# Two transformer layers in one software pipeline over 32 pairs, with another set-up order

**Profiler page.** The page is one execution under the profiler, slowest core; times in us unless marked ns, Lnnn a source line. Parts: engine busy times, 40 slices in busy tenths (PEclk is TensorE's granted clock), DMA queues, the critical chain, the costliest instruction groups (busy, mean ns, idle before and its releaser), DMA issues.

```text
span 1143.9 us, 25953 instructions
## 1 busy us (share of the span) xinstructions
PE 1079.8 (94%) x8682; PEld 921.4 (81%) x8682; DVE 761.0 (67%) x1329; ACT 589.6 (52%) x1950; POOL 444.4 (39%) x783
## 2 busy tenths in 40 slices
PE   5989999999999999999967899999999999999995
PEld 2788888888888888888844678888888888888884
DVE  4357666677666677666655457777777777777764
ACT  3266666876666876666863334433443333343331
POOL 3123434343434343434222324444444444444432
PEclk9989999999999999999987989999999999999997
DMA  7411110111110111110142511111111111111111
GB/s 225 163 39 53 49 58 23 60 60 58 41 57 23 60 60 58 41 57 25 43 125 90 216 38 57 56 55 55 55 55 46 55 45 48 36 49 51 57 37 56
DMA packets 44769, 72.43 MB, mean 63 GB/s; under 512 B 8624, under 2 KB 12816, under 8 KB 44720
## 3 DMA queue, kind: packets, MB, share of 16 engines
q1 hardware_dynamic: 44720, 71.80, 19.7%
HBM read 54.97 MB, written 16.79 MB: 63 GB/s over the span
## 4 chain that ended last, share of the span: by engine, by line
PE 91%; ACT 3%; DVE 2%; POOL 2%; issue 1%; DMA 1%; POOLq 0%; DVEq 0%; ACTq 0%; SPq 0%
PE bank L1262 22%; PE bank L1263 21%; PE bank L1264 21%; PE bank L1315 5%; PE bank L1305 3%; PE bank L1328 3%; PE bank L1257 3%; PE bank L1389 2%; PE bank L1344 2%; PE bank L1380 2%; ACT room L677 1%; PE bank L1362 1%; PE bank L1337 1%; PE bank L1369 1%; PE bank L1188 1%
## 5 line engine op out<-in xcount | busy, mean ns | idle before, releaser
L1262 PE MATMUL bank<-xt_hi,w_hi 128*128 128x256 f32 x768 | 226.0, 294 | 0.4 <-DVEq L883 0.4
L498 POOL TENSOR_SCALAR stat<-stat 128x1 f32<-128x1 f32 x128 | 34.6, 270 | 476.6 <-DVE stat L926 462.4
L1263 PE MATMUL bank<-xt_lo,w_hi 128*128 128x256 f32 x768 | 216.2, 281 | 0.0
L1264 PE MATMUL bank<-xt_hi,w_lo 128*128 128x256 f32 x768 | 215.6, 281 | 0.0
L669 ACT ACTIVATE prob<-prob,neg_max 128x128 f32<-128x128 f32 x512 | 199.3, 399 | 13.1 <-DVE neg_max L950 13.0
L688 ACT ACTIVATE th<-z_s 128x512 f32<-128x512 f32 x64 | 40.4, 631 | 249.5 <-POOL z_s L536 249.5
L1262 PE MATMUL bank<-w_hi,xt_hi 128*128 128x512 f32 x384 | 158.7, 413 | 0.0
L1263 PE MATMUL bank<-w_lo,xt_hi 128*128 128x512 f32 x384 | 151.5, 395 | 0.0
L1264 PE MATMUL bank<-w_hi,xt_lo 128*128 128x512 f32 x384 | 151.5, 395 | 0.0
L1262 PEld LDWEIGHTS bank<-xt_hi,w_hi 128*128 128x128 f32 x768 | 146.9, 191 | 3.4 <-issue 1.1
L1263 PEld LDWEIGHTS bank<-xt_lo,w_hi 128*128 128x128 f32 x768 | 146.3, 191 | 0.0
(11 more groups left out here) (116 smaller groups left out, 2234.5 us busy)
## 6 DMA issues: line engine op xcount, KB each, us to landing
x_in<-in_x_dram SPq DMA_DIRECT2D x32, 256.0 KB, 2.7
x_res<-in_x_dram SPq DMA_DIRECT2D x32, 256.0 KB, 2.9
between_layers<-x_res SPq DMA_DIRECT2D x32, 256.0 KB, 2.0
x_in<-between_layers SPq DMA_DIRECT2D x32, 256.0 KB, 2.8
x_res<-between_layers SPq DMA_DIRECT2D x32, 256.0 KB, 2.9
out_dram<-x_res SPq DMA_DIRECT2D x32, 256.0 KB, 3.1
prob<-in_L_cond_emb_w_dram SPq DMA_DIRECT2D x8, 512.0 KB, 7.3
prob<-in_L_cond_W_emb_dram SPq DMA_DIRECT2D x8, 512.0 KB, 6.9
```

The costliest lines, as they stand in the source:

```text
L1262: pe.matmul(o, hi, w_h, start=first, stop=False)
L1263: pe.matmul(o, hi, w_l, start=False, stop=False)
L1264: return pe.matmul(o, lo, w_h, start=False, stop=stop)
```

**Timings so far.**

- median of 3 runs: 1145.03 us (1142.34 to 1146.18)
- the profiled execution: 1145.71 us, span 1143.9 us
- TensorE matmul busy: 1079.8 us, 94%
- VectorE busy: 761.0 us, 67%
- ScalarE busy: 589.6 us, 52%
- GpSimd busy: 444.4 us, 39%
- share of the chain that ended last: TensorE 91%, ScalarE 3%, VectorE 2%, GpSimd 2%

**Reference program.**

```python
# layer 0
xn = layer_norm(x, norm_w, norm_b)
q = xn @ q_w + q_b;  k = xn @ k_w + k_b          # 16 heads
att = softmax(q k^T + (1 - mask) * -1e6)
v = (xn @ v_w + v_b) * mask
y = att v
# layer 1
q = softmax over a head's features (xn @ Wq + bq)        # 8 heads
k = softmax over tokens (xn @ Wk + bk + (1 - mask) * -1e6)
v = (xn @ Wv + bv) * mask
y = q (k^T v)
# both
scale, shift = split(silu(cond) @ emb_w + emb_b)         # cond: 32 x 1024, emb_w: 1024 x 1024
h = layer_norm(y, w2, b2) * (1 + scale) + shift
x = x + silu(h) @ out_w + out_b
```

**Patch.** One pipeline of 32 pairs replaces the two of 16. `Stage` counts run on over both layers; there is no `finished` signal and no drain. A step number i tells which parts are added. Layer 1's key and value weights are split in step G-2 (G = 16), its query weights in step G-1, its output weights in step G. Step G-1 (`step_mixed`) does layer 0's attention of its last pair beside layer 1's projections of its first. Both layers' embedding products are done in the start and in step 0. The bias product goes from four full 128-column matmuls per weight to four of 32 columns side by side, with a sum over the partitions. The order of the steps in the two loops stays.

```diff
@@ driver of every engine
-            step(at(0), None, None, None, 1)
-            weights()
-            step(at(1), at(0), None, None, 0)
-            film()
-            step(at(2), at(1), at(0), None, 1)
-            with eng.Fori(first, last + 1, 2 * GROUP) as k:
...
-            step(None, None, None, at(G) + (-1), 1)
+        def steps(eng, step, some):
+            for i in some:
+                step(i, pair(i + 2), pair(i + 1), pair(i), second(i - 1), (i + 1) % 2)
...
+        LOOPS = ((1, G - 4), (G + 2, 2 * G - 3))
@@ tensor
-                        for c in range(C):
-                            last = pe.matmul(bank[BANKS[l]["BIAS"][j]][:], norm_b_wide[:, c, :], raw[j][:, c],
-                                             start=(c == 0), stop=(c == C - 1))
-                        last.then_inc(S[l]["bias_pe"].sem, 1)
+            def bias_part(l, j, b):
+                claim(b, times(bias_act, TURN[l, j]))
+                pe.wait_ge(spread, l + 1)
+                pe.wait_ge(w_in[l][j], 32)
+                for c in range(C):
+                    last = pe.matmul(bank[b][32 * c:32 * (c + 1), :], norm_b_32[:, c, :], raw[l][j][c // 2][:, c % 2],
+                                     start=True, stop=True, tile_position=(0, 32 * c))
+                last.then_inc(bias_pe, 1)
+            def bias_sum(l, j, b, as_column):
...
+                if as_column:
+                    for c in range(C):
+                        last = pe.matmul(bank[b][:, c:c + 1], part[:, c * P:(c + 1) * P], ones_32nd[:, 0:1],
+                                         start=True, stop=True)
+                else:
+                    last = pe.matmul(bank[b][:], ones_32nd[:], part[:], start=True, stop=True)
+                last.then_inc(bias_sum_pe, 1)
...
+            def start():
+                f = pair(0)
+                for b in range(GROUP):
+                    turn(f, b)
...
+                bias_part(0, WQ, 2)
+                bias_part(0, WK, 3)
+                need(0, WQ)
+                queries0(f, 0, 0)
+                bias_sum(0, WQ, 5, True)
+                queries0(f, 0, 1)
+                bias_part(0, WV, 2)
+                need(0, WK)
+                keys(0, f, 0, 0)
+                bias_sum(0, WK, 5, True)
+                keys(0, f, 0, 1)
+                need(0, WV)
+                values(0, FIRST, f, 0, 0)
...
+                values(0, FIRST, f, 0, 1)
+                embed(0, range(KE), 5, EMB_SUMS[0])
+                for b in range(GROUP):
+                    turn(pair(1), b)
+            def step_mixed(i, n, f, k, late, slot):
+                scores(k, 1 - slot, 0)
+                need(1, WK)
+                pe.wait_ge(mask_moved, 16 * len(PART_ROWS))
+                keys(1, f, slot, 0)
+                keys(1, f, slot, 1)
+                turn_probs(k, 0, (0, 1))
+                scores(k, 1 - slot, 1)
+                output(0, FIRST, late + (-1), 1)
+                turn_probs(k, 0, (2, 3))
+                need(1, WV)
+                values(1, MIXED, f, slot, 0)
+                bias_part(1, WQ, 1)
+                weigh(k, 1 - slot, 0)
...
+            start()
+            steps(pe, step0, (0,))
+            loop(pe, step0, *LOOPS[0], recount)
+            steps(pe, step0, (G - 3, G - 2))
+            steps(pe, step_mixed, (G - 1,))
+            steps(pe, step1, (G, G + 1))
+            loop(pe, step1, *LOOPS[1], recount)
+            steps(pe, step1, range(2 * G - 2, 2 * G + 1))
@@ scalar
+            def high_part(l, j, some=range(C)):
+                act.wait_ge(w_in[l][j], 32)
+                act.wait_ge(norm_in[l], 16 * 2)
+                if l == 1:
+                    act.wait_ge(*done(s[{WK: "pb_pe", WV: "kb_pe", WQ: "v_pe", WO: "o_pe"}[j]], LAST0))
+                for c in some:
...
+                        act.activation(hi[l][j][:, c], a, ACT.Identity, scale=col[:, l, NW, c:c + 1]
+                                       ).then_inc(w_high[l][j], 1)
@@ vector
+            def low_part(l, j, some=range(C)):
+                for c in some:
+                    dve.wait_ge(w_high[l][j], c + 1)
+                    last = dve.scalar_tensor_tensor(out=lo[l][j][:, c], in0=raw[l][j][c // 2][:, c % 2],
+                                                    scalar=0.5 if j == WO else col[:, l, NW, c:c + 1],
+                                                    in1=hi[l][j][:, c].bitcast(F32), op0=ALU.mult, op1=ALU.subtract)
+                if C - 1 in some:
+                    last.then_inc(w_split[l][j], 1)
@@ sync
+            def start():
+                load_norm(0)
+                load_front(0, pair(0))
+                load_weight(0, WQ)
...
+                load_weight(0, WK)
+                sp.dma_start(cond_rows, t["cond_2048"]).then_inc(cond_in, 16)
+                load_weight(0, WV)
...
+                load_emb(0, range(4))
+                load_front(0, pair(1))
+                load_weight(0, WO)
+                for j in (WQ, WK):
+                    sp.wait_ge(bias_pe, TURN[0, j])
+                    sp.wait_ge(w_split[0][j], 1)
+                    load_emb(0, (4 + 2 * j, 5 + 2 * j))
```

More of the change, by code:

```diff
@@ L249, in build @@
+        s |= stages("kt_pe kt_out qt_out att_out kmax0 kmax1 kexp0 kexp1 krec q_pe q_add qmax qsub qexp qsum qrec", B)
+        for n in ("x_in_full", "res_in", "stored", "mask_row_in"):
+            s[n] = [Stage(sem(f"{n}{b}")) for b in range(GROUP)]
         src = [t["x"], middle]
         dst = [middle, out]
[L253 to L270, removed]
-            step(at(0), None, None, None, 1)
-            weights()
-            step(at(1), at(0), None, None, 0)
-            film()
-            step(at(2), at(1), at(0), None, 1)
-            with eng.Fori(first, last + 1, 2 * GROUP) as k:
[L278 to L289, removed]
-            step(None, None, None, at(G) + (-1), 1)
@@ new lines, in pair, with second, loop @@
+        def pair(i):
+            return At(None, i * GROUP) if 0 <= i < 2 * G else None
+        def second(i):
+            return None if pair(i) is None else pair(i) + 1
+        def steps(eng, step, some):
+            for i in some:
+                step(i, pair(i + 2), pair(i + 1), pair(i), second(i - 1), (i + 1) % 2)
+        def loop(eng, step, first, last, recount=None):
+            start, end = first * GROUP, (last - 1) * GROUP
+            with eng.Fori(start, end + 1, 2 * GROUP) as k:
+                if recount:
+                    recount(k, -start)
+                for i in range(2):
+                    here = At(k, i * GROUP)
+                    step(None, here + 2 * GROUP, here + GROUP, here, here + (-1), (first + i + 1) % 2)
+            if recount:
+                recount(None, end)
@@ new lines, in _ @@
+            start()
+            steps(sp, step0, (0,))
+            loop(sp, step0, *LOOPS[0])
+            steps(sp, step0, (G - 3, G - 2))
+            steps(sp, step_mixed, (G - 1,))
+            steps(sp, step1, (G, G + 1))
+            for b in range(GROUP):
+                sp.wait_ge(*landed(s["stored"], pair(G - 1), b))
+            loop(sp, step1, *LOOPS[1])
+            steps(sp, step1, range(2 * G - 2, 2 * G + 1))
+            for b in range(GROUP):
+                sp.wait_ge(*landed(s["stored"], pair(2 * G - 1), b))
@@ L589, in _ @@
+            pool.wait_ge(consts, 1)
+            start()
+            steps(pool, step0, (0,))
+            loop(pool, step0, *LOOPS[0])
+            steps(pool, step0, (G - 3, G - 2, G - 1))
+            steps(pool, step1, (G, G + 1))
+            loop(pool, step1, *LOOPS[1])
+            steps(pool, step1, range(2 * G - 2, 2 * G + 1))
         @block.scalar
@@ new lines, in q_out @@
+            def q_out(f, slot, pair):
+                act.wait_ge(*done(s["pa_pe" if pair == 0 else "pb_pe"], f))
+                act.wait_ge(*done(s["qk_pe"], f + (-GROUP - 1)))
+                from_bank = bank[FIRST["Q"][pair]][:].rearrange("p (c n) -> p c n", c=2)
+                qv = chunks(q_t[:, slot, :])
+                for j in range(2):
+                    c = 2 * pair + j
+                    last = act.activation(qv[:, c, :], from_bank[:, j, :], ACT.Identity, bias=col[:, 0, QB, c:c + 1])
+                last.then_inc(s["pa_out" if pair == 0 else "pb_out"].sem, GROUP)
@@ new lines, in k_out @@
+            def k_out(l, f, slot, pair):
+                act.wait_ge(*done(s["ka_pe" if pair == 0 else "kb_pe"], f))
+                act.wait_ge(*done(s["qk_pe"], f + (-GROUP - 1)))
+                from_bank = bank[(FIRST, SECOND)[l]["K"][pair]][:].rearrange("p (c n) -> p c n", c=2)
+                kv = chunks((k_t, k_exp)[l][:, slot, :])
+                for j in range(2):
+                    c = 2 * pair + j
+                    last = act.activation(kv[:, c, :], from_bank[:, j, :], ACT.Identity, bias=col[:, l, KB, c:c + 1])
+                last.then_inc(s["ka_out" if pair == 0 else "kb_out"].sem, GROUP)
@@ new lines, in k_exps @@
+            def k_exps(f, slot, pair):
```

(234 more changed lines are left out.)

1905 lines of the change are left out of this document (861 added, 1044 removed).

**Outcome.** The edit saved 3.0% of the run time.

The changed kernel takes 1110.12 us (median of 4 runs, 1106.18 to 1114.09) against 1144.48 us: 0.9701 of the time before, interval 0.9681 to 0.9722. The profiled execution is its fastest run, 1106.18 us with a span of 1104.4 us.

The account below looks back on a forecast made before the run. TensorE was taken to bound the long stretches, and a chain of loads, conversions and hand-overs the set-up and the layer change. Savings of 12 + 16 + 8 + 7 - 3 = 40 us off 1145 gave 1105 us, range 1091 to 1122.

Parts of the forecast that it names:

- Idle time between the layers: Between the layers: conversions moved beside layer 0's last steps and pairs kept in flight leave 6 us idle; 16 us saved.
- the three windows: Stretches between the layers holding 6.4, 11.2 and 5.0 us of TensorE idle time, 22.6 us in all.
- Layer 1's bias products: Between the layers: these products shrink as layer 0's do; 8 us saved.
- The clock between the layers: Granted clock of 0.89, 0.77 and 0.94 gives away 3.3, 6.9 and 1.8 us, partly in idle time; 7 us saved.
- Denser steps: Three already dense steps: extra work for ScalarE and VectorE; 3 us against the saving.
- both layers' loads in the first step: Slower case: embedding loads stall the first step, other work three mixed steps; saving eaten, about 1150 us, chance 0.02.
- The set-up: Before the first scores: narrower bias products and conversions right ahead of projections; scores at 47 us, 12 us saved.
- Loops left alone: The loops and the kernel's end keep their order, so nothing there moves.

**Why the prediction came out as it did.**

The time was forecast at 1105 us (1091 to 1122) and is 1110.12; a saving of 40 us was forecast and 34.4 came. The direction and the place of the gain were right, but that the sum came so close is luck. In the two profiled executions (span 1143.9 and 1104.4 us) the hand-over, from layer 0's pair 13 to layer 1's first pair, is 41.3 us shorter where the terms add up to 28 (16 + 8 + 7 - 3), and everything outside it is 1.8 us longer where 12 us were to be saved.

**Main cause.** The change is faster because layer 1's first pairs are projected while layer 0's last pairs are still in softmax, so TensorE has a second pair to turn to. With everything else of the change kept and only this overlap taken out (layer 1's first steps held back until layer 0's last output), the kernel took 1146.58 us, 0.2% more than the 1143.82 us of the kernel before beside it. The trace of that run splits the price of 36.1 us in the hand-over: 23.1 us of TensorE idle time and 13.0 us of busy time for nearly the same matmuls at a granted clock of 0.88 instead of 1.00. With the query weights' splitting also moved behind layer 0's last output it was still 1146.34 us. So loading and splitting layer 1's weights early shows no gain without the overlap. Against the kernel before, the overlap's part is smaller than 36.1 us: 13.4 of the hand-over's 41.3 us are bias and embedding products that shrank or moved, which leaves 28 for idle time and clock. Why the drain without the overlap costs more than that of the kernel before stays open.

**Idle time between the layers, forecast at 16 us saved.** Measured: 25.7 us of idle time became 5.1, 20.6 saved. Right in kind and too low, mostly because the three windows that the sum used covered 90 of the 152 us of the hand-over and held 22.6 of its 25.7 us of idle time.

**Layer 1's bias products, forecast at 8 us saved.** With the four matmuls of each product one after the other in the same 32 columns, and not side by side in four groups of columns, the hand-over was 8.05 us longer. But the narrow products need sums that the kernel before didn't have. Before, products and the turning of two biases took 12.6 us there; now products and sums take 6.4. So 6.25 us of TensorE time are saved, a little less than forecast. The Trainium skill, TensorE: Matmul & The Clock Gate, Part 3 on packing small matmuls, says that the array can be addressed in smaller tiles that run several matmuls at once. The trace agrees: a product's eight records span 1.06 us side by side and 3.62 us in a row.

**The clock between the layers, forecast at 7 us saved.** The granted clock was 0.90 over the hand-over before and is 1.00 now. TensorE's busy time there fell by 20.8 us; less the 6.25 of the bias products and the 7.15 of the embedding product, 7.4 remain for the clock. That agrees with the term, though as a remainder and not as a measurement. Clock and idle time go together: with layer 1's first steps held back, the granted clock was 0.59 to 0.83 in each 10 us from 590 to 650 us. The Trainium skill says on the same page (What's actually happening) that the array's default is the throttled state and activity releases it. The trace agrees: waits of 4.96, 4.95 and 4.08 us lie in that stretch, and in the changed kernel, whose longest wait in the hand-over is 1.4 us, the clock is 1.00.

**Denser steps, priced at 3 us against.** No run isolates this term. TensorE waits 1.0 us for the splitting in the changed kernel's hand-over, where it stood in the chain for 5.38 us before, and all of its idle time there is 5.1 us, less than the 6 that the sum left before adding these 3.

**Layer 1's embedding product, not in the sum.** Its matmuls and the turned result took 7.15 us of the hand-over before (1.92, 1.92 and 3.31). They take 5.7 us of the changed kernel's step 0, the step behind the set-up, and the next pair's scores wait another 1.6 us for VectorE to finish the result. So the hand-over gains it and step 0 gives it back. The prediction put this move at nothing, though it spoke of both layers' loads in the first step.

**The set-up, forecast at 12 us saved, first scores at 47 us.** This is the term that failed. The first projection does start 12.1 us earlier (19.9 instead of 32.0), but the first scores came at 50.7 us in the changed kernel's fastest run, only 8.3 us earlier than before. Between the two stand 4.0 us of bias work that used to come ahead of the projections (one product of 1.06 us, sums of 0.95, 0.95 and 1.02) and 2.0 us more idle time (4.2 against 2.2). The prediction expected the scores to be held by the embedding tiles; in the trace TensorE waits for no tile before them, but 2.0 us for the conditioning rows and 2.2 us for VectorE's `xt_lo`, the low part of the second pair's activations. And 3.0 of the 8.3 us are layer 0's turned embedding, which only moved behind the scores. The saving comes from the bias products: with the four matmuls of each one after the other, the first scores came at 59.9 us, against 59.0 in the kernel before, so the new order shows no gain of its own in these traces.

**The start varies, which the sum didn't have.** In two other traces with the same set-up the first scores came at 54.9 and 55.5 us. TensorE waits at about 39 us for the conditioning rows, as ScalarE computes their tanh only after layer 0's output weights have landed. Where it waited 1.8 and 2.0 us the granted clock was 0.93 from 38 to 61 us; where it waited 3.2 and 3.7 us it was 0.71 and 0.74, and pair 0's addition of the output bias came at 67.1 and 67.6 us instead of 61.1. With tanh and silu put ahead of the output weights' splitting the kernel took 1106.04 us (0.9644 to 0.9676 of before, against 0.9681 to 0.9722 for the changed kernel), its four runs within 1.3 us of each other instead of 7.9. So taking this wait away gave back about 4 us of the median. How it does so isn't shown: without the wait the granted clock still fell, to 0.78 from 38 to 61 us.

**Loops left alone.** From pair 1 to pair 13 the changed kernel needs 414.8 us against 411.3. The sum had nothing there. 1.9 of the 3.5 us fall in the first of these steps, right behind step 0, and how the time is divided between step 0 and this one changes from trace to trace (45.8 and 36.1 us in the changed kernel, 47.0 and 35.1 with layer 1's first steps held back). The rest falls in eleven steps. No run isolates it, and it stays open.

**What to carry to other kernels.**

Where two stages of a pipeline meet, count the emptied and the refilled pipeline as one cost, and price the whole stretch from the last full step to the next full step: idle time and the lower clock behind it. Preparing the next stage's weights early showed no gain here (1146.58 us against 1143.82) until the next stage's work could also run in the gaps of the old one. Work that is moved from one stage to another must be booked twice, as a gain where it leaves and as a cost where it arrives: 7.15 us here in the one and 7.3 in the other.

**What was not expected of the hardware.**

A difference of some 1.8 us in when a load lands went with a start 6 us longer. Layer 0's output weights were split from 35.4 us in the changed kernel's own trace and from 37.1 and 37.3 us in two others with the same set-up. TensorE's wait near 39 us was 2.0 us in the first and 3.2 and 3.7 in the others, and behind the longer wait a 512-column matmul took 0.63 us instead of 0.40. The timeline of the run in which layer 1's first steps were held back shows it:

```profile
41.91 1.03 PE L1428 MATMUL bank<-ident,yn 32*128 32x32 f32 x8 [3.21 <-DVE yn L1026]
43.89 0.63 PE L1259 MATMUL bank<-w_hi,xt_lo 128*128 128x512 f32 x1
```

Against the changed kernel's own trace:

```profile
40.86 0.50 PE L1267 MATMUL bank<-w_hi,xt_hi 128*128 128x512 f32 x1
41.67 0.40 PE L1267 MATMUL bank<-w_hi,xt_hi 128*128 128x512 f32 x1
```

The changed kernel's four runs lie 8 us apart (1106.18 to 1114.09), and with this wait taken out they lie 1.3 us apart. That its slower runs started late is inferred from those other traces, as the one trace of the changed kernel is of its fastest run. One profile of a kernel shows only one of the cases. The clock isn't tied to this wait alone: with the wait gone it was 0.50 from 50 to 56 us, and the kernel took 1106.04 us all the same.
